# A decoder layer on one core: the order of VectorE's list in the even units of the attention, and the place of x's joins, are changed

## The diff under test

In DVE's even unit the cos products and sums of the queries of u + 1 are put between the softmax steps of u, the first two sums ahead of the maximum; ACT's two last swaps stand before the shift of the maxima and before the exponentials. In DVE's odd unit the first two cos products stand after the output's split. The joins of x's blocks stand earlier on POOL (two before the split of Wq, two between the sin products of unit 1), block 1 goes to rows of `k_rot` of its own, and the sums of x are spread over units 1 and 2. The stores of the rotated keys are issued inside the first stage's loop. In the third unit the splits on POOL and the rounds on ACT are in another order, and POOL's first odd unit is taken out of the loop, with `split_wo` ahead.

```diff
--- before.py
+++ after.py
@@ -219,6 +219,7 @@
         A11_RAW, A12_RAW, A21_RAW, A22_RAW = (raw_part(a, k) for a in range(2) for k in range(2))
         RAW_OF = {1: A11_RAW, 2: A12_RAW, 4: A22_RAW, 7: A11_RAW, 5: A21_RAW, 6: A22_RAW, 3: A12_RAW}
         X4_F32, X5_F32 = pair(k_rot[:, 4, :]), pair(k_rot[:, 3, :])
+        X1_F32 = pair(k_rot[:, 5, :])
         X6_F32, X7_F32 = pair(late_f32[:, 4 * BANK:6 * BANK]), pair(late_f32[:, 8 * BANK:10 * BANK])
         FIRST_FAST = 2
 
@@ -454,8 +455,10 @@
 
             def keep_k(p, done):
                 sp.wait_ge(rotated, QK_K + 4 * p + 4)
-                sp.dma_start(k_dram[2 * p:2 * p + 2].rearrange("g p k -> p g k"), k_rot[:, 2 * p:2 * p + 2, :]).then_inc(done, 16)
-
+                sp.dma_start(k_dram[bass.ds(2 * p, 2)].rearrange("g p k -> p g k"),
+                             k_rot[:, bass.ds(2 * p, 2), :]).then_inc(done, 16)
+
+            keep_k(0, d_kept[0])
             with sp.Fori(1, PAIRS - 1) as p:
                 next_wv(p)
                 store_v(p, 2)
@@ -463,6 +466,7 @@
                 store_v(p, 3)
                 store_v(p + 1, 0)
                 store_v(p + 1, 1)
+                keep_k(p, d_kept[0])
             sp.wait_ge(tr_filled, TR_SETUP + 4 * (PAIRS - 1) + 2)
             load_wq(0)
             sp.wait_ge(biased, TILES)
@@ -485,8 +489,6 @@
             for n in range(2):
                 sp.wait_ge(d_stored[n], 32 * PAIRS - 16)
             load_v(0, True)
-            for p in range(PAIRS - 1):
-                keep_k(p, d_kept[p // 2])
             sp.wait_ge(tr_filled, TR_STAGE1)
             load_wo(0, 0)
             keep_k(PAIRS - 1, d_kept[1])
@@ -515,7 +517,7 @@
                 sp.wait_ge(d_stored[n], 32 * PAIRS)
             load_wo(0, 1)
             for n in range(2):
-                sp.wait_ge(d_kept[n], 32)
+                sp.wait_ge(d_kept[n], (48, 16)[n])
             move_k(1)
             sp.wait_ge(wq_split, 2 * CH)
             load_wq(2)
@@ -1153,6 +1155,8 @@
                 exponentials(u)
                 move_sum(u)
                 swap_q(u + 1, 1 - t, 2)
+                if u == 2:
+                    round_x(7, X7_F32, x_summed, 3)
                 swap_q(u + 1, 1 - t, 3)
 
             round_wq(0)
@@ -1187,7 +1191,7 @@
                         act.wait_ge(qk_filled, QK_Q + 2 * GROUP * FIRST_FAST)
                     else:
                         for n in range(2):
-                            act.wait_ge(d_kept[n], 32)
+                            act.wait_ge(d_kept[n], (48, 16)[n])
                 else:
                     wait_filled(act, i, g - 1, 1)
                 copy(W_OF[i][0], RAW_OF[i]).then_inc(w_rounded, 1)
@@ -1269,10 +1273,10 @@
                     keep_m1(g + 2, 1)
                     round_weight(7, g + 2)
                     round_weight(6, g + 2)
+                swap_c12(g + 1, 0)
                 move_max(2 * g + 2)
+                swap_c12(g + 1, 1)
                 exponentials(2 * g + 2)
-                swap_c12(g + 1, 0)
-                swap_c12(g + 1, 1)
                 move_sum(2 * g + 2)
                 if not last:
                     for i in (5, 3):
@@ -1286,14 +1290,12 @@
             unit(2, 0)
             for i in (1, 2, 4):
                 round_weight(i, FIRST_FAST)
-            round_x(7, X7_F32, x_summed, 3)
             round_x(6, X6_F32, x_summed, 4)
-            act.wait_ge(qk_filled, QK_Q + 2 * GROUP * FIRST_FAST)
             round_x(5, X5_F32, x_summed, 2)
+            keep_m1(FIRST_FAST, 0)
+            keep_m1(FIRST_FAST, 1)
             round_weight(7, FIRST_FAST)
             round_weight(6, FIRST_FAST)
-            keep_m1(FIRST_FAST, 0)
-            keep_m1(FIRST_FAST, 1)
             round_x(4, X4_F32, x_ready, X_PLACE[5])
             round_weight(5, FIRST_FAST)
             round_weight(3, FIRST_FAST)
@@ -1638,7 +1640,7 @@
                 dve.wait_ge(rope_sin, n - QK_K + 1)
                 t = u % 2 if isinstance(u, int) else t
                 if isinstance(u, int) and u == 1 and h == 0:
-                    dve.wait_ge(d_kept[0], 32)
+                    dve.wait_ge(d_kept[0], 48)
                 tt(q_rot[t][:, :, h, :], by_batch(cos_part[:, b, :]), by_batch(swapped[:, b, :]), ALU.add).then_inc(rotated, 1)
 
             def add_output(u, t, i, src):
@@ -1677,10 +1679,10 @@
             def sum_x_first():
                 dve.wait_ge(x_joined, 4)
                 sum_x(0, X7_F32, X7_F32, X5_F32, ALU.subtract)
-                sum_x(1, X5_F32, X5_F32, X6_F32, ALU.subtract)
+                sum_x(1, X5_F32, X5_F32, X1_F32, ALU.subtract)
 
             def sum_x_second():
-                sum_x(2, X6_F32, X7_F32, X6_F32, ALU.add)
+                sum_x(2, X6_F32, X7_F32, X1_F32, ALU.add)
                 sum_x(3, X4_F32, X4_F32, X6_F32, ALU.subtract)
 
             def add_kept(i, g, j, src, dst, kept, done):
@@ -1713,13 +1715,13 @@
 
             def odd_unit(g):
                 u = 2 * g + 1
-                for j in range(2):
-                    sum_cos(u + 1, j, 0, q_rot[0][:, :, j, :])
                 output_lo(u - 1, 0)
                 for j in range(2):
                     turn_scores(u, j)
+                sum_cos(u + 1, 0, 0, q_rot[0][:, :, 0, :])
                 for j in range(2):
                     cap_scores(u, 1, j)
+                sum_cos(u + 1, 1, 0, q_rot[0][:, :, 1, :])
                 for j in range(2):
                     find_max(u, j)
                 sum_add(u + 1, 0, 0, 0)
@@ -1749,30 +1751,30 @@
                 add_c22(g + 1, 1)
                 for j in range(2):
                     turn_scores(u, j)
+                sum_cos(u + 1, 0, 1, q_rot[1][:, :, 2, :])
                 for j in range(2):
                     cap_scores(u, 0, j)
+                sum_cos(u + 1, 1, 1, q_rot[1][:, :, 3, :])
+                sum_add(u + 1, 0, 1, 2)
                 add_c12(g + 1, 0)
+                sum_add(u + 1, 1, 1, 3)
                 for j in range(2):
                     find_max(u, j)
                 add_c12(g + 1, 1)
-                for j in range(2):
-                    sum_cos(u + 1, j, 1, q_rot[1][:, :, 2 + j, :])
-                join_max(u)
                 if not last:
                     add_c11(g + 2, 0)
+                join_max(u)
                 shift(u, 0)
                 shift(u, 1)
+                sum_cos(u + 1, 2, 1, q_rot[1][:, :, 0, :])
                 if not last:
                     add_c11(g + 2, 1)
-                for j in range(2):
-                    sum_add(u + 1, j, 1, 2 + j)
                 find_sum(u, 0)
                 find_sum(u, 1)
-                sum_cos(u + 1, 2, 1, q_rot[1][:, :, 0, :])
+                sum_cos(u + 1, 3, 1, q_rot[1][:, :, 1, :])
+                sum_add(u + 1, 2, 1, 0)
                 join_sum(u)
-                sum_cos(u + 1, 3, 1, q_rot[1][:, :, 1, :])
-                for j in range(2):
-                    sum_add(u + 1, 2 + j, 1, j)
+                sum_add(u + 1, 3, 1, 1)
                 add_output(u - 1, 1, 0, RING[0])
                 add_output(u - 1, 1, 1, SC[0])
                 add_output(u - 1, 1, 2, SC[1])
@@ -1792,8 +1794,10 @@
                 join_max(u)
                 shift(u, 0)
                 shift(u, 1)
-                if u == 2:
+                if u == 1:
                     sum_x_first()
+                else:
+                    sum_x_second()
                 q_cos(u + 1, 1 - t, 1)
                 find_sum(u, 0)
                 find_sum(u, 1)
@@ -1803,8 +1807,6 @@
                 q_add(u + 1, 1)
                 q_add(u + 1, 2)
                 q_cos(u + 1, 1 - t, 3)
-                if u == 2:
-                    sum_x_second()
                 add_output(u - 1, 1 - t, 0, ring(t, 0))
                 q_add(u + 1, 3)
                 add_output(u - 1, 1 - t, 1, ring(t, 1))
@@ -2030,12 +2032,6 @@
                 pool.tensor_tensor(rows, rows, row_inv[:, j, :].unsqueeze(2).broadcast_to([P, ROWS, BLK]),
                                    ALU.mult).then_inc(probs_ready, 1)
 
-            def first_unit():
-                for h in range(GROUP):
-                    q_sin(1, 1, h)
-                normalise(0, 0)
-                normalise(0, 1)
-
             def unit(u, t):
                 q_sin(u + 1, 1 - t, 0)
                 q_sin(u + 1, 1 - t, 1)
@@ -2070,11 +2066,17 @@
                 wait_rounded(pool, i, g)
                 lo_part(W_OF[i][1], RAW_OF[i], W_OF[i][0]).then_inc(w_ready, 1)
 
-            def odd_unit(g, last=False):
+            def odd_unit(g, first=False, last=False):
                 u = 2 * g + 1
+                if first:
+                    split_wo(g)
                 q_sin(u + 1, 0, 0)
                 q_sin(u + 1, 0, 1)
-                split_wo(g)
+                if not first:
+                    split_wo(g)
+                else:
+                    split_weight(5, g + 1)
+                    split_weight(3, g + 1)
                 q_sin(u + 1, 0, 2)
```

(29 more changed lines are left out.)

## The program it belongs to

```python
x = x + linear(layernorm(x), w * block_mask, bias)            # 512 -> 512
xn = layernorm(x)
q = rope(xn @ Wq)    # 32 heads of 128
k = rope(ctx @ Wk)   # 8 heads, each shared by 4 query heads
v = ctx @ Wv
p = softmax(where(mask == 0, -1e9, q @ k.T / sqrt(128)))
x = x + (p @ v) @ Wo
x = x + lora_experts(layernorm(x))   # 4 experts of rank 16, the top 2 chosen
# rope(a) = a * cos + rotate_half(a) * sin
```

## The kernel as it stood

| | before |
|---|---|
| time, median of 3 runs | 627.83 us (627.66 to 628.7) |
| the profiled execution's own time | 628.05 us |
| its span in the profile | 626.0 us |
| PE busy | 567.2 us (91%) |
| DVE busy | 496.7 us (79%) |
| ACT busy | 298.7 us (48%) |
| POOL busy | 337.7 us (54%) |
| mean granted clock of PE | 0.966 |

### One profiled run, no edit

The page is one execution under the profiler, slowest core; times in us unless marked ns, Lnnn a source line. Parts: engine busy times, 40 slices in busy tenths (PEclk is TensorE's granted clock), DMA queues, the critical chain, the costliest instruction groups (busy, mean ns, idle before and its releaser), DMA issues.

```text
span 626.0 us, 9035 instructions
## 1 busy us (share of the span) xinstructions
PE 567.2 (91%) x2906; PEld 457.0 (73%) x2906; DVE 496.7 (79%) x805; ACT 298.7 (48%) x603; POOL 337.7 (54%) x256
## 2 busy tenths in 40 slices
PE   5999999999979949799799799989989989995995
PEld 5988898887858736678587577857868767773884
DVE  5687585778868881969987996998899699697975
ACT  4443243445742453746454573554557456361502
POOL 0254414134497279874865868486495857235023
PEclk9999999999979979899899999989999998997999
DMA  9851212284141000410211040021103001100003
GB/s 306 280 129 30 89 40 95 73 280 169 35 138 64 34 1 0 135 68 1 101 67 34 0 167 34 0 101 67 34 22 146 34 0 59 53 25 1 2 1 135
DMA packets 30034, 47.67 MB, mean 76 GB/s; under 512 B 5876, under 2 KB 14324, under 8 KB 30008
## 3 DMA queue, kind: packets, MB, share of 16 engines
q1 hardware_dynamic: 30008, 47.34, 22.9%
HBM read 36.85 MB, written 10.49 MB: 76 GB/s over the span
## 4 chain that ended last, share of the span: by engine, by line
PE 60%; DVE 18%; issue 9%; POOL 7%; ACT 4%; DMA 1%; DVEq 1%; SPq 0%; ACTq 0%; POOLq 0%
PE bank L540 16%; PE bank L542 15%; PE bank L541 15%; PE bank L738 5%; PE bank L755 5%; DVE rope_tmp L1358 4%; DVE k_rot L1358 3%; ACT rope_tmp L976 2%; POOL wide_lo L1964 2%; DVE xacc L1358 2%; PE bank L546 2%; DVE turned L1358 1%; PE bank L920 1%; DVE half_max L1589 1%; POOL rope_tmp L2024 1%
## 5 line engine op out<-in xcount | busy, mean ns | idle before, releaser
L2024 POOL TENSOR_TENSOR rope_tmp<-rope_tmp,sinT 128x512 f32<-128x512 f32 x64 | 87.9, 1377 | 125.4 <-ACT rope_tmp L976 125.2
L540 PE MATMUL bank<-wide_hi,mid_hi 128*128 128x512 f32 x320 | 125.4, 392 | 2.5 <-DVE k_rot L1358 1.3
L542 PE MATMUL bank<-wide_hi,mid_lo 128*128 128x512 f32 x320 | 124.7, 390 | 0.0
L541 PE MATMUL bank<-wide_lo,mid_hi 128*128 128x512 f32 x320 | 124.6, 389 | 0.0
L1964 POOL TENSOR_TENSOR wide_lo<-raw,wide_hi 128x512 fp32r<-128x512 f32 x64 | 87.0, 1378 | 22.0 <-ACT wide_hi L976 21.4
L976 ACT ACTIVATE rope_tmp<-bank 64x512 f32<-64x512 f32 x88 | 52.1, 592 | 64.6 <-PE bank L542 50.6
L976 ACT ACTIVATE mid_hi<-bank 128x512 fp32r<-128x512 f32 x64 | 33.2, 602 | 91.0 <-PE bank L755 91.0
L540 PEld LDWEIGHTS bank<-wide_hi,mid_hi 128*128 128x128 f32 x320 | 60.1, 188 | 16.6 <-issue 2.2
L542 PEld LDWEIGHTS bank<-wide_hi,mid_lo 128*128 128x128 f32 x320 | 60.1, 188 | 12.7
L541 PEld LDWEIGHTS bank<-wide_lo,mid_hi 128*128 128x128 f32 x320 | 60.1, 188 | 12.4
L540 PE MATMUL bank<-xnT_hi,wide_hi 128*128 128x512 f32 x136 | 56.3, 414 | 12.1 <-POOL wide_lo L1964 12.1
(11 more groups left out here) (164 smaller groups left out, 1280.5 us busy)
## 6 DMA issues: line engine op xcount, KB each, us to landing
raw<-in_L_xattn_Wq SPq DMA_DIRECT2D x8, 1024.0 KB, 5.6
raw<-in_L_xattn_Wo SPq DMA_DIRECT2D x16, 512.0 KB, 4.1
v_now<-v_scratch SPq DMA_DIRECT2D x8, 512.0 KB, 3.4
k_scratch<-k_rot SPq DMA_DIRECT2D x4, 1024.0 KB, 7.0
v_scratch<-turned SPq DMA_DIRECT2D x14, 256.0 KB, 2.3
k_rot<-k_scratch SPq DMA_DIRECT2D x7, 512.0 KB, 5.1
raw<-in_ctx SPq DMA_DIRECT2D x8, 256.0 KB, 4.6
q_mem<-in_L_xattn_Wv SPq DMA_DIRECT2D x4, 512.0 KB, 5.2
```

The costliest lines, as they stand in the source:

```text
L540: pe.matmul(dst, lhs[0], rhs[0], start=first, stop=False, skip_group_check=goes_on)
L541: pe.matmul(dst, lhs[0], rhs[1], start=False, stop=False, skip_group_check=goes_on)
L542: return pe.matmul(dst, lhs[1], rhs[0], start=False, stop=last, skip_group_check=goes_on)
L2024: pool.tensor_tensor(swapped[:, b, :], swapped[:, b, :], sinT[:, t * UTOK:(t + 1) * UTOK], ALU.mult).then_inc(rope_sin, 1)
```

## Forecast, written ahead of the run

PE was taken to bound the odd steady units and DVE's list the even ones. Gains of 21 + 3 + 3 + 1 = 28 us, less 2 us for slowness beside POOL, gave 602 us, between 596 and 612.

## Timing with the edit

The kernel now needs 4.3% less time.

The changed kernel takes 601.43 us (median of 4 runs, 599.6 to 602.75) against 628.17 us before (4 runs, 627.66 to 628.7). The ratio is 0.9572, with a 95% interval of 0.9544 to 0.9600: 26.9 us faster, between 25.1 and 28.6. The profiled execution has a span of 600.2 us, before 626.0.

A forecast was written before the change was run, and what follows sets the result against it.

The forecast's parts named there:

- the 2 us taken off for slowness: Last two query additions: part of their 3.23 us may be slowness beside POOL and stay, so 2 us is taken back.
- as forecast (3 to 4): Even units: DVE's list should end some 3 to 4 us sooner, about when PE ends its output products.
- The two last additions wait for ACT's swaps and POOL's products.: Even units, DVE: the two last query additions take 3.23 us for work of about 1.2 because of these waits.
- 4.2 us for each of five even units, 21 us.: Even units: 4.2 of the 4.8 us from PE's wait and the slower scores behind it are gained, five times.
- the forecast's 1.7 us for the clock: Scores behind PE's 3.13 us wait: 16 products take 3.63 us against 1.95 elsewhere, counted for each even unit.
- 3 us for the last even unit.: Last even unit: gains 3 us, having no next products to hide behind.
- 3 us for the joins and 1 us for the third unit.: Before unit 1, joins leave PE's path: 3 us; third unit, about 2.3 us lost, about 3 back: 1 us net.
- The way in which it might have ended slower: First stage and maximum: joins, stores hold up Wq's split and first-stage weights, moved additions delay the maximum; 631 us, slower 0.05.

## Review

### Why the prediction was right, and where it was not

The forecast was 602 us, and the kernel took 601.43. The place of the gain and its largest term were right; the reason given for it was half wrong. That the total came out within 1 us is in part luck. Of the forecast gain of 26 us the even and odd units of the loop were to give 21, and gave 21.1 in the profile. The last unit and what follows it gave 2.2 us more than forecast, everything up to unit 4 gave nothing (0.6 us lost in the profile) where 4 us stood in the sum, and the 2 us taken off for slowness were not due: three errors that nearly cancel.

**The main cause.** The even units were bound by the end of DVE's list, which PE's scores of the next unit wait for: PE stood idle 3.1 us in each, and ran the odd unit behind it at a lower mean clock in four of five. The new order of the even lists on DVE and ACT ends DVE's list in time. Put into the old kernel alone, these two lists gave a ratio of 0.9608, 24.6 us of the 26.9, with PE busy for all of the 25.92 us of an even unit. The last addition that the scores need now ends 25.3 us behind the start of the unit instead of 28.9, 3.6 us sooner, as forecast (3 to 4). The list got shorter although it does the same work, for two reasons. The additions of the queries have both inputs in SBUF and stand still when they begin beside a POOL operation; in the new order they begin while POOL is idle. Four even units' 16 query additions went from 1167 ns to 664 ns on average. And DVE waits less. Of the 3.1 us by which an even unit is shorter, 2.2 are busy time of DVE (24.4 to 22.2 us) and 0.9 idle time. Over the whole kernel DVE's busy time fell from 496.7 us to 475.9 with the even lists alone, and to 468.8 with the whole change.

**"The two last additions wait for ACT's swaps and POOL's products."** This step failed. In the trace before, POOL had finished the products at 350.3 us, and the additions of that unit ran from 352.1 us on, for 1.77 and 1.53 us, beside POOL's splits and normalisation; begun while POOL is idle, they take 0.68 and 0.63. A kernel with the sums of the first two queries ahead of the maximum and ACT's swaps early, but with the last two additions still behind the inverse sums (the reciprocals for the softmax, for which POOL's normalisation waits), had its products early too, and its additions still took 1.54 us each, beside the normalisation; it gained 14.6 us. The forecast had named slowness beside POOL as a doubt and taken 2 us off for it; that sign was wrong. The new order takes the additions out of POOL's way, so the slowness went away with it.

**Both engines' lists are needed.** With DVE's new list alone, and ACT's swaps left behind the exponentials, the kernel gained 5.3 us: DVE stood idle for 2.00 us until ACT had swapped the third query, POOL's splits moved under DVE's additions, and PE still waited 2.41 us in each even unit. The forecast took DVE's and ACT's lists as one and didn't see that ACT's few copies decide when POOL is busy.

**"4.2 us for each of five even units, 21 us."** The profiles show 21.1 us between the scores of unit 4 and of unit 14. Of this 15.9 us lie in the even units, about 3.2 each, the wait and little else. The other 5.3 lie in the odd units behind them, and are the granted clock of PE. The kernel before shows it in one profile, in the windows of two odd units, each behind the same wait of 3.1 us:

```profile
core 0: us, PE busy (x) PEld busy (x) DVE busy (x) ACT busy (x) POOL busy (x), PEclk, DMA share, GB/s
357.32:382.12 24.80, 24.80 (x117) 19.04 (x117) 22.49 (x33) 13.03 (x28) 17.37 (x15) 0.93 0.31 106
465.15:488.32 23.17, 23.17 (x117) 18.25 (x117) 21.66 (x33) 13.02 (x28) 16.69 (x14) 1.00 0.33 113
```

The first has a mean granted clock of 0.93 and takes 24.80 us, the second 1.00 and 23.17 us. Four of the five odd units before were of the slow kind, 1.65 us each, 6.6 us together; after the change none was. DVE's new odd list took 1.2 us of that back: with it put back as before, odd units took 23.20 us instead of 23.41. So the forecast's 1.7 us for the clock was the right price, but is paid behind most of the waits and not behind each: in a kernel with the old even and odd lists and the rest of the change the wait was 3.1 us too, and three of five odd units were slow.

**"3 us for the last even unit."** Undersized: from the scores of unit 14 to the end the profile is 5.2 us shorter. The last unit itself gave 3.0 us. At its end PE had waited 7.20 us for DVE's additions to xacc, and now waits 0.83, before and after:

```profile
571.58 3.78 PE L755 MATMUL bank<-pT,v_now 64*128 64x256 f32 x16 [7.20 <-DVE xacc L1358]
...
548.05 2.00 PE L757 MATMUL bank<-pT,v_now 64*128 64x256 f32 x16 [0.83 <-issue]
```

This is 6.4 us less, but another wait inside the unit grew from 1.33 to 3.13 us, and its mean clock is 0.94 instead of 0.97. The other 2.2 us came behind the unit: after the long wait PE ran its next 32 products at a mean clock of 0.60 in 6.1 us, and now they take 3.9 us at full clock.

**"3 us for the joins and 1 us for the third unit."** Together oversized. The wait of 3.48 us that the joins caused did shrink to 0.23, and from the scores of unit 0 to those of unit 2 four profiles with the new joins took 45.5 us and four with the old ones 48.0 to 49.2: the joins' 3 us are there (2.4 to 3.7). But the two joins that now run from 127 us on meet DVE's rotation of the last keys: two of its operations there took 1.53 and 2.78 us instead of 0.68 and 0.69, the last rows of the norm came later, and PE waited 1.3 us in two places there where it had waited 0.17. How much the first stage lost is not clear, since up to the scores of unit 0 the kernels with the old joins took 151.4 to 153.4 us and those with the new ones 152.2 to 154.5. Within the gain above, the stretch from unit 0's to unit 1's scores became 0.8 us longer (17.87 instead of 17.06), in which a small maximum on DVE took 1.26 us instead of 0.16. The third unit's order gave nothing: with it put back as before the ratio was 0.9575 instead of 0.9572, since the wait that it lengthens (8.94 us instead of 6.64) is paid for by shorter waits later. Up to the scores of unit 4 the four profiles with the new joins took 272.05 to 274.79 us and the four with the old ones 272.65 to 274.22, so no gain of the setup is left there. The kernel with all of the change but the even and odd lists was 2.6 us faster than before (1.3 to 4.0); of the 2.8 us by which its profile is shorter, 1.7 are one slow odd unit less. How the rest divides between the joins, the stores and the sums of x was not tried.

**The way in which it might have ended slower** was that the joins and stores would hold up the first stage, and that the moved additions would delay the maximum. Both came, and both were small: 1.1 us in the first stage in the two profiles, by DVE's slower rotation and not by the split of Wq; and the row maximum of an even unit stands 15.8 us behind the start of its scores instead of 14.6, which costs nothing there, since PE is busy for the whole of the unit.

### What to carry to other kernels

When the end of an engine's in-order list bounds a unit, look at the length of each operation and not only at its waits: an addition that takes 0.68 us in one place and 1.77 us in another, on data that are long ready, is a place to gain without removing any work. Where the list doesn't bound the unit, the same move is worth nothing: the new odd list took 6.5 us off DVE's busy time and none off the kernel's. Move such operations to where the neighbour on the same memory is idle; the lever may be a third engine's list, here two copies on ACT that decide when POOL runs. And price a wait of PE with the clock behind it, but as something that happens behind most such waits, not behind each.

### What the runs showed of the hardware

- VectorE's 128x512 float32 operations with both inputs in SBUF took 0.63 to 0.69 us when they began while GpSimd was idle (all 67 in the kernel before). Of 68 that began beside a GpSimd operation 66 took over 1 us and ended 0.50 to 0.60 us after that operation's end. With an input in PSUM all 308 took at most 0.70 us.
- GpSimd's 128x512 operations took 1.3 us alone, and 1.69 and 1.74 us in the unit of the kernel before that is shown, where such a VectorE operation had begun ahead of them.
- Where PE stood idle for 3.1 us ahead of the scores its clock fell behind the wait in four of five cases in the kernel before, and in three of five in the kernel with the old even and odd lists and the rest of the change. After 2.4 us it fell in three of five (DVE's even list alone), after 1.4 us in none of five (the first two queries ahead). Each fall cost 1.65 us in the odd unit behind it.
